# Placing edges with whole-step masks and picks, and merged masks and sums in the tensor passes of a graph network

**Profile.** One profiled execution on the slowest core, in us unless ns is written; L12 is line 12 of the kernel. 1 busy time (PEld: TensorE's weight loads), 2 busy tenths in 40 slices (PEclk: granted clock), 3 DMA queues, 4 the chain that ended last, 5 costly groups with the idle time before them and its releaser, 6 DMA issues. The chain is left out here.

```text
span 20263.4 us, 468819 instructions
## 1 busy us (share of the span) xinstructions
PE 14869.5 (73%) x131634; PEld 12301.2 (61%) x131634; DVE 15171.2 (75%) x26062; ACT 7978.6 (39%) x14133; POOL 10662.0 (53%) x9885
## 2 busy tenths in 40 slices
PE   2111111111299998999999899899999998999998
PEld 1000000000199997999899899666666666777776
DVE  6555555555566666666777777899999998999998
ACT  1555555565444443555333233333333331222221
POOL 2555656566433332333233233577777775666665
PEclk8555555555599999999999999999999999999999
DMA  5211111111155553555555455455555554444444
GB/s 180 65 60 59 62 60 63 61 60 62 57 153 154 153 154 110 144 144 144 117 125 125 103 126 125 118 134 134 135 135 135 135 134 116 131 131 131 132 132 110
DMA packets 4035808, 2335.32 MB, mean 115 GB/s; under 512 B 3457554, under 2 KB 3504254, under 8 KB 4034942
## 3 DMA queue, kind: packets, MB, share of 16 engines
q1 hardware_dynamic: 3901281, 2108.81, 39.6%
q0 software_dynamic: 102912, 210.97, 3.0%
q10 hardware_dynamic: 31389, 13.36, 0.2%
HBM read 1592.27 MB, written 740.16 MB: 115 GB/s over the span
## 5 line engine op out<-in xcount | busy, mean ns | idle before, releaser
L614 POOL DMA_INDIRECT edge_rows<-rows,place x3125 | 3053.5, 977 | 2056.4 <-DVE place L510 1070.7
L546 PE MATMUL counter_ps<-ones_b,ident_b 128*128 128x325 bf16 x3125 | 717.6, 413 | 4427.8 <-DMA edge_index<-meta 2269.3
L546 PEld LDWEIGHTS counter_ps<-ones_b,ident_b 128*128 128x128 bf16 x3125 | 398.4, 131 | 4747.6 <-DMA edge_index<-meta 2283.5
L1333 DVE TENSOR_TENSOR e_prod<-e_w,e_z 128x1280 f32<-128x1280 f32 x1776 | 2638.0, 1485 | 320.1 <-PE e_w L1298 319.9
L1436 POOL TENSOR_TENSOR e_prod<-e_prod 128x640 f32<-128x640 f32 x1776 | 2564.8, 1467 | 77.2 <-DVE e_prod L1333 77.2
L871 PE MATMUL e_acc<-e_outer,e_ohlo 128*128 128x64 f32 (+1 forms) x21312 | 2598.6, 275 | 0.6 <-POOL e_outer L945 0.2
L885 DVE TENSOR_TENSOR e_masked<-e_gps,e_rows 128x512 f32<-128x512 f32 x2664 | 1813.6, 692 | 988.5 <-PE e_gps L860 988.4
L1298 PE MATMUL e_w<-w,e_hT 49*128 49x320 f32 x14208 | 2395.4, 455 | 190.2 <-DVE e_prod L1333 189.4
L945 POOL TENSOR_TENSOR e_outer<-e_rows,e_msg 128x512 f32<-128x512 fp8e4 x1332 | 1408.2, 1057 | 2114.9 <-DVE e_msg L893 2114.9
L871 PEld LDWEIGHTS e_acc<-e_outer,e_ohlo 128*128 128x128 f32 x21312 | 2484.4, 192 | 1.2 <-issue 1.2
L1308 PE MATMUL e_sums<-e_outer,e_ohlo 128*128 128x232 f32 (+1 forms) x14208 | 2389.5, 321 | 7.4 <-POOL e_outer L1472 4.2
(11 more groups left out here) (268 smaller groups left out, 24616.6 us busy)
## 6 DMA issues: line engine op xcount, KB each, us to landing
e_ohT<-turned_targets SPq DMA_DIRECT2D x888, 512.0 KB
turned_targets<-e_ohT SPq DMA_DIRECT2D x444, 512.0 KB, 3.0
e_half<-turned_sources SPq DMA_DIRECT2D x888, 256.0 KB
e_rows<-edge_rows SPq DMA_DIRECT2D x1332, 144.0 KB
e_rows<-edge_rows SPq DMA_DIRECT2D x444, 304.0 KB
e_rows<-edge_rows SPq DMA_DIRECT2D x444, 272.0 KB
turned_sources<-e_half SPq DMA_DIRECT2D x444, 256.0 KB, 2.7
e_attrs<-edge_rows SPq DMA_DIRECT2D x444, 256.0 KB
```

Of the source, the lines that this page charges most:

```text
L614: pool.indirect_dma_start(K.rows_d, bass.IndirectOffsetOnAxis(place[:, s, k:k + 1], axis=0), rows[:, s, k, :], None).then_inc(scattered[s] ...
L1333: v.tensor_tensor(prod[:, G.k % R2, 4 * h:4 * h + 4, :].rearrange("p t (j q) -> p t j q", j=NJ), w_ps[:, :, 0:WN].rearrange("p t (j q) -> ...
```

**Timings so far.**

| | before |
|---|---|
| median of 3 runs | 20265.16 us |
| the profiled execution | 20264.99 us |
| its span | 20263.4 us |
| PE busy | 14869.5 us, 73% |
| VectorE busy | 15171.2 us, 75% |
| ScalarE busy | 7978.6 us, 39% |
| GpSimd busy | 10662.0 us, 53% |
| first and last product of the tensor passes | 12865.2 and 20201.1 us |
| first scatter matmul of the first pass | 5531.4 us |

**Computes.**

```python
edge_index = jnp.stack([src, dst])
x = _layernorm(x + _L0_gnn_ref(x, edge_attr_8, node_vec1, ..., edge_index), axis=-1)
x = _layernorm(x + _L1_gnn_ref(x, edge_index, ...), axis=-1)
x = _layernorm(x + _L2_gnn_ref(x, edge_index, ...), axis=-1)
x = _layernorm(x + _L3_gnn_ref(x, edge_attr_48, edge_attr_3, ..., edge_index), axis=-1)

# _L3_gnn_ref, NS = 16, NV = 4
w = relu(edge_attr @ w1 + b1) @ w2 + b2
wa = w[:, :256].reshape(E, 16, 16); wb = w[:, 256:].reshape(E, 16, 4)
x = node_attr[dst]
msg_s = jnp.einsum('ei,eij->ej', x, wa) * inv
msg_v = jnp.einsum('ei,eij,ec->ejc', x, wb, sh1) * inv
out = _seg_mean(jnp.concatenate([msg_s, msg_v.reshape(E, 12)], -1), src, N)
...
# then a second time with fc1, batch norms and wb as (E, 4, 16)
```

**Change tried.** In `place_edges` the marks are made by ScalarE, as the distance of a bucket to the edge's bucket and then one Relu over the whole step; VectorE picks with one product and one sum over the whole step, and makes the two low one-hot masks with one instruction each, against an iota that TensorE has put in PSUM. The snapshot has one buffer instead of five. In `tensor_pass` the masks of two banks become one instruction, both halves are folded and totalled in one, and in the second pass all eight tiles are gathered and masked at once and the scattered sums have one bank instead of two.

```diff
@@ place_edges, VectorE @@
-                if not (first and s == 0):
-                    v.wait_ge(counted, q)
-                for k in range(SUB):
-                    ins = v.tensor_scalar(ones[:, k, :], bucket[:], meta[:, s, 0, k:k + 1], float(-MID), ALU.subtract,
-                                          ALU.is_equal)
-                ins.then_inc(marked, 1)
+                for side, at in ((1, 4 * C_LOS), (2, 4 * C_LOD)):
+                    v.tensor_tensor(lows[:, s, :, at:at + P], meta[:, s, side, :].unsqueeze(2).to_broadcast([P, SUB, P]),
+                                    iota.unsqueeze(1).to_broadcast([P, SUB, P]), ALU.is_equal, saturate=False)
...
+                v.wait_ge(marked, q + 1)
+                v.sem_inc(dve_go, 1)
                 v.wait_ge(snapped, q + 1)
-                for k in range(SUB):
-                    ins = v.scalar_tensor_tensor(junk[:, k, :], K.c("bucket"), meta[:, s, 0, k:k + 1], snap[:, s, 0:NB], ALU.is_equal,
-                                                 ALU.mult, accum_out=pos[:, k:k + 1])
-                ins.then_inc(picked, 1)
+                v.sem_inc(dve_go, 1)
+                v.tensor_tensor(junk[:], ones[:], snap[:, 0:NB].unsqueeze(1).to_broadcast([P, SUB, NB]), ALU.mult
+                                ).then_inc(multiplied, 1)
+                v.wait_ge(multiplied, q + 1)
+                v.sem_inc(dve_go, 1)
+                v.tensor_reduce(pos[:], junk[:], AX.X, ALU.add).then_inc(picked, 1)
@@ place_edges, ScalarE @@
-                nc.scalar.copy(snap[:, s, 0:NB], counter).then_inc(snapped, 1)
                 act.wait_ge(loaded[s], turn * 64 + 64)
                 act.sem_inc(act_go, 1)
+                if not (first and s == 0):
+                    act.wait_ge(marked, q)
+                    act.sem_inc(act_go, 1)
+                for k in range(SUB):
+                    ins = nc.scalar.activation(dist[:, k, :], K.c("bucket"), ACT.Abs, scale=-1.0,
+                                               bias=meta[:, s, 0, k:k + 1])
+                ins.then_inc(measured, 1)
...
-                for k in range(SUB):
-                    for side in range(2):
-                        ins = nc.scalar.activation(far[:, k, side, :], iota[:], ACT.Abs, scale=-1.0,
-                                                   bias=meta[:, s, 1 + side, k:k + 1])
...
-                for side, at in ((0, 4 * C_LOS), (1, 4 * C_LOD)):
-                    ins = nc.scalar.activation(lows[:, s, :, at:at + P], far[:, :, side, :], ACT.Relu, scale=-1.0,
-                                               bias=K.c("one"), saturate=False)
-                ins.then_inc(filled, 1)
+                if not (first and s == 0):
+                    act.wait_ge(counted, q)
+                    act.sem_inc(act_go, 1)
+                    act.wait_ge(multiplied, q)
+                    act.sem_inc(act_go, 1)
+                nc.scalar.copy(snap[:, 0:NB], counter).then_inc(snapped, 1)
+                nc.scalar.activation(ones[:], dist[:], ACT.Relu, scale=-1.0, bias=K.c("one")).then_inc(marked, 1)
@@ tensor_pass @@
-    HG = 2
-    PERB = 4 if second else 2
-    GB = 4 // PERB
+    HG = 1 if second else 2
     TG = SB // HG
+    PERB = TG // 2
...
-        sums = W.ps("sums", [P, RS, BANK])
+        sums = W.ps("sums", [P, BANK])
-        gps = W.ps("gps", [P, GB, BANK])
+        gps = W.ps("gps", [P, 2, BANK])
@@ TensorE's stages of the second pass; scatter waits for added up to G.n instead of G.n - 1 @@
-                run_groups(pe, [offsets, weights_of(0), (1, lambda G: gather(G, 0)), (0, hide), weights_of(1),
-                                (1, lambda G: gather(G, 1)), (ALAG, scatter)])
+                run_groups(pe, [offsets, weights_of(0), (1, lambda G: gather(G, 0)), (1, lambda G: gather(G, 1)), (0, hide),
+                                weights_of(1), (ALAG, scatter)])
@@ VectorE: mask over TG tiles in one instruction, fold and total over all eight tiles @@
             if second:
-                run_groups(v, [(3, dot), contract_of(0), (1, lambda G: OV.fetch(v, G)), (ALAG + 1, add), (2, lambda G: fold(G, 0)),
-                               (1, lambda G: mask(G, 0)), (2, lambda G: fold(G, 1)), contract_of(1), total_of(0), total_of(1),
-                               (1, lambda G: mask(G, 1))])
+                run_groups(v, [(3, dot), contract_of(0), (1, lambda G: OV.fetch(v, G)), (ALAG + 1, add), (2, fold),
+                               (1, lambda G: mask(G, 0)), contract_of(1), (WLAG + 1, total)])
             else:
                 run_groups(v, [(1, lambda G: mask(G, 0)), contract_of(0), (1, lambda G: OV.fetch(v, G)), (ALAG + 1, add),
-                               (1, lambda G: mask(G, 1)), total_of(0), contract_of(1), total_of(1), (1, lambda G: fold(G, 0)),
-                               (1, lambda G: fold(G, 1))])
+                               (1, lambda G: mask(G, 1)), (WLAG + 1, total), contract_of(1), (1, fold)])
```

More of the change, by code:

```diff
@@ L27 @@
 NB = NGS * NGD
-MID = NB // 2
 NBLK = NGS * HS
@@ L362, in place_edges @@
         a8 = sb("a8_s", [P, SLOTS, SUB * DE])
-        far = sb("far", [P, SUB, 2, P], BF16)
-        iota = sb("iota_b", [P, P], BF16)
+        dist = sb("dist", [P, SUB, NB], BF16)
         junk = sb("junk", [P, SUB, NB])
         ident = sb("ident_b", [P, P], BF16)
-        bucket = sb("bucket_b", [P, NB], BF16)
         ones = sb("ones_b", [P, SUB, NB], BF16)
@@ L380, in place_edges @@
         off_ps = K.ps(ctx, "off_ps", [P, 2, BANK])
-        snap = K.ps(ctx, "snap", [P, SLOTS, BANK])
+        iota = off_ps[:, 0, 0:P]
+        snap = K.ps(ctx, "snap", [P, BANK])
         loaded = [K.sem(f"b_loaded{s}") for s in range(SLOTS)]
@@ L388, in place_edges @@
                                             K.sem("b_based"))
-        place_step, placed, copied, measured, filled = (K.sem("b_place_step"), K.sem("b_placed"), K.sem("b_copied"),
-                                                        K.sem("b_measured"), K.sem("b_filled"))
+        place_step, placed, copied, measured, spread = (K.sem("b_place_step"), K.sem("b_placed"), K.sem("b_copied"),
+                                                        K.sem("b_measured"), K.sem("b_spread"))
         slot_free, sp_go, pool_go, act_go = K.sem("b_slot_free"), K.sem("b_sp_go"), K.sem("b_pool_go"), K.sem("b_act_go")
-        dve_go = K.sem("b_dve_go")
+        dve_go, multiplied = K.sem("b_dve_go"), K.sem("b_multiplied")
         groups_ready, offs_turned, offs_ready, offs_stored = (K.sem("b_groups_ready"), K.sem("b_offs_turned"),
@@ L425, in load @@
                     sp.sem_inc(sp_go, 1)
-                    sp.wait_ge(filled, q - SLOTS + 1)
+                    sp.wait_ge(copied, q - SLOTS + 1)
                     sp.sem_inc(sp_go, 1)
@@ L465, in _ @@
             v.memset(opad[:], 0)
-            v.tensor_copy(iota[:], K.c("iota"))
             v.tensor_copy(ident[:], K.c("ident"))
-            v.tensor_scalar(bucket[:], K.c("bucket"), float(-MID), None, ALU.add)
             step(v.tensor_tensor(earlier[:], K.c("iota")[:, 0:SUB].unsqueeze(1).to_broadcast([P, SUB, SUB]),
@@ L474, in _ @@
             v.sem_inc(rows_ready, 1)
+            v.wait_ge(spread, 1)
             def rank(q, s, first, turn):
@@ L539, in _ @@
             pe.wait_ge(const_ready, 1)
-            pe.matmul(counter, K.c("ident"), K.base[:], start=True, stop=False, skip_group_check=True).then_inc(based, 1)
+            pe.matmul(counter, K.c("ident"), K.base[:], start=True, stop=False, skip_group_check=True)
+            pe.matmul(iota, K.c("ident"), K.c("iota"), start=True, stop=True).then_inc(based, 1)
             def count(q, s, first, turn):
@@ L555, in _ @@
         def _(act):
-            act.wait_ge(const_ready, 1)
             act.wait_ge(rows_ready, 1)
             act.wait_ge(based, 1)
+            act.sem_inc(spread, 1)
             def fill(q, s, first, turn):
[L562 to L567, removed]
-                nc.scalar.copy(snap[:, s, 0:NB], counter).then_inc(snapped, 1)
                 act.wait_ge(loaded[s], turn * 64 + 64)
                 act.sem_inc(act_go, 1)
+                if not (first and s == 0):
[5 more added lines that the diff above has]
+                ins.then_inc(measured, 1)
                 if not first:
@@ L577, in fill @@
                                ).then_inc(copied, 1)
-                if not (first and s == 0):
-                    act.wait_ge(filled, q)
-                    act.sem_inc(act_go, 1)
-                for k in range(SUB):
-                    for side in range(2):
-                        ins = nc.scalar.activation(far[:, k, side, :], iota[:], ACT.Abs, scale=-1.0,
-                                                   bias=meta[:, s, 1 + side, k:k + 1])
-                ins.then_inc(measured, 1)
-                act.wait_ge(copied, q + 1)
-                act.sem_inc(act_go, 1)
                 act.wait_ge(measured, q + 1)
                 act.sem_inc(act_go, 1)
```

(64 more changed lines are left out.)

**Outcome.** The kernel needs nearly the same time, 0.29% less.

The changed kernel takes 20210.03 us (12 runs, 20205.26 to 20217.1) against 20265.41 us before (12 runs): ratio 0.9971, 95% interval 0.9962 to 0.998. That is 55 us where 1,045 were forecast.

A forecast was written before the change was run, and what follows sets the result against it. The prediction took VectorE to bound placing before and GpSimd after, with TensorE setting the tensor passes. It summed 20265 - 1025 (placing) - 20 (second pass) = 19,220 us, range 19,090 to 19,480 us.

The forecast's parts named there:

- VectorE (28 to 30 us): Placing, per step: two masks, a product and a sum at 24 to 26 us, with some 4 us left as before.
- ScalarE (22 us): Placing, per step: 25 distances near 0.5 us each, one Relu of about 7.5 us, and its copies.
- Both lie under GpSimd's 32 us, which becomes the bound. Gain 8.2 us x 125 = 1,025 us: Placing: VectorE and ScalarE need less than GpSimd, so GpSimd sets the step; 1,025 us saved over 125 steps.
- The forecast's first reading: Placing before the change: VectorE bounds the step, idle on "issue" 11.3 us a step; the change removes its 50 small instructions.
- GpSimd's bound of 31.9 us: Placing, per step: 25 scatters at 0.978 us, 24.5 us, plus 7.4 us of issue gaps.
- The strongest way to the other side: Placing: single buffers make ScalarE and VectorE take turns, 48 us a step, kernel about 21,200 us; chance of slower 0.05.
- Merged masks and sums shorten VectorE only. Gain near nothing: First tensor pass: TensorE's loop with the first product sets 8.9 us a group, so shorter VectorE work gains almost nothing.
- the term that was put at 0.05: Second tensor pass: gathering all eight tiles before the hidden layer may save 0.05 us a group, 20 us.

**Why the prediction was wrong: the engines' work was right, the loop through a late signal was missing.**

- Main cause. The forecast took placing to go from 40.4 to 32.2 us a step, because VectorE (28 to 30 us) and ScalarE (22 us) would lie under GpSimd's 31.9. It went from 40.6 to 40.9. The step that failed is "Both lie under GpSimd's 32 us, which becomes the bound. Gain 8.2 us x 125 = 1,025 us": it compares the engines' own work and puts the time that a signal takes between them at nothing. The step is set by a loop that was never summed: snapshot 0.4, Relu 7.1, count 5.7, and 27.9 us on average (median 36) from the end of a count to the next snapshot, together 41.1 us. What makes the last term long is one signal of TensorE, that of the finished count, which arrives 39 and 54 us late in two of four steps while GpSimd scatters. With the scatters taken out, and all 25 matmuls kept, the term fell to 14.5 us, ended by VectorE's product, and the step from 41.2 to 28.0 us. With the marks added in pairs, so that a count has 13 matmuls, the term was 18.7 us, a step 35.5 us, and the whole kernel took 19,548 us, 0.9695 of before (0.9671 to 0.9719). With one matmul a count instead of 25 ScalarE did not wait for the count in any step, and a step took 35.5 us; there ScalarE's own small instructions, slowed in their turn, filled the 27.7 us.
- The forecast's first reading was "VectorE is the bound, and not by its work alone: ahead of its marks and picks it is idle on 'issue'". That idle time was real, but the forecast took it for a cost of VectorE's small instructions that goes when they go. In the step shown here it starts only when GpSimd has scattered for some 18 us (in others 16 to 34 us after the end of a pause). The timeline of before, VectorE's picks:

```profile
3020.90 0.54 DVE L496 SCALAR_TENSOR_TENSOR junk<-consts,meta_s,snap 128x325 f32<-128x325 f32 x1
3021.38 0.54 DVE L496 SCALAR_TENSOR_TENSOR junk<-consts,meta_s,snap 128x325 f32<-128x325 f32 x1
3023.88 0.55 DVE L496 SCALAR_TENSOR_TENSOR junk<-consts,meta_s,snap 128x325 f32<-128x325 f32 x1 [1.31 <-issue]
3025.29 0.56 DVE L496 SCALAR_TENSOR_TENSOR junk<-consts,meta_s,snap 128x325 f32<-128x325 f32 x1 [0.62 <-issue]
```

  The scatters of this step began at 3004.07. The picks come every 0.47 us up to 3021.4 and then every 1.4 us or more, the very pace that ScalarE's distances fell to when one count matmul was left. So small instructions of several engines are held up while the scatters run; the change freed VectorE of them and left TensorE's 50 (25 matmuls, 25 weight loads) in a loop in which nothing runs ahead, as marks and snapshot have one buffer each. Whether more buffers alone would have helped was not tried. That the two kernels are slowed by one cause is read from the traces; before itself was not altered there.
- The sizes held. Product, sum and masks took 8.61, 8.62 and 3.48 us, and VectorE's step without scatters 28.0 us, the low end of the 28 to 30 that were forecast.
- GpSimd's bound of 31.9 us was too low by 3.0 us: it was read from a trace in which GpSimd had pauses. With none (one matmul a count, and ScalarE making 5 of the 25 distances) 25 scatters took 34.9 us. The most that could be won in placing is therefore estimated at 40.6 - 34.9 = 5.7 us a step, 710 us, not 1,025; adding the marks in pairs won most of it.
- The strongest way to the other side (a step of 48 us, a kernel of 21,200 us) named the single buffers, but with ScalarE and VectorE taking turns. They did overlap; the wait was for TensorE's signal.
- The tensor passes gained 93 us, not 20; alone they measured 0.9954 (0.9939 to 0.9969). "Merged masks and sums shorten VectorE only. Gain near nothing" failed for the first pass, where a group fell from 8.90 to 8.78 us. There, in the groups at 15,000 us, the first product starts 1.40 us after the edge weights' first matmul where it was 1.56, and the products' wait for the weights falls from 63.4 to 20.0 us in 2000 us. What made those 0.16 us was not tried. In the second, the step from 7.47 to 7.38 us is the term that was put at 0.05.

**What to carry to other kernels.**

Before an engine's idle time on "issue" is booked as a gain, ask what else is running when it starts: here the same instructions ran at full pace until the indirect scatters had gone on for 16 us or more. Where signals pass round between engines in a loop, sum the loop with the time from the end of one instruction to the start of the one it releases, not only the busy time of each engine, and keep the number of small instructions in it low, on every engine.

**What the runs showed of the hardware.**

While GpSimd issued indirect scatters back to back (one each 1.265 us), the signal that ends 25 small matmuls came 39 and 54 us late in two of four steps. Which engine is held up changes: with 25 matmuls ScalarE's small instructions kept 0.46 us each; with one matmul no count was waited for, and 12 of them went at 0.46 us each and the following ones at 1.4. SyncE took 0.70 us for the issue of a load instead of 0.33. Without the scatters none of this was seen. TensorE's clock has no part in it: the granted clock was 0.53 of full speed with 13 matmuls (near the lower level, 1.2 GHz) and 1.0 with one (2.4 GHz), and the step was 35.5 us in both. The DMA engines were busy 0.19 of the time. Which queue or path fills up was not found, nor whether the profiler's recording of the instructions takes part in it.

With the marks added in pairs, a scatter that overlapped this addition, which has both its inputs in SBUF, took 1.72 us on average, the others 0.97; beside VectorE's product, which reads one of its inputs from PSUM, a scatter took 0.96. The Trainium skill, page "SBUF — State Buffer", section "SBUF: two separate sides", says that a VectorE instruction with two SBUF inputs and a GpSimd instruction that reads SBUF shut each other out of a shared pair of ports for the whole instruction. The 1.72 us agree with that, if the scatter's reading of its row numbers is such a read; no run here takes that apart. The late signals are another thing: in the changed kernel they came while the scatters kept their 963 ns on average.
